# Attention with the tokens normalised on ScalarE, from a shift made on GpSimd, first in each step

## The chip, the core and the metric

The kernel runs on one NeuronCore of a Trainium2 chip. Its engines take their instructions each from a queue of its own, in order, and wait for one another through semaphores: TensorE (PE in the rows; PEld is its loading of weights), VectorE (DVE), ScalarE (ACT), GpSimd (POOL) and SyncE (SP). The metric is the time of one execution on the device in microseconds; of several executions the median is given.

## What is computed

Four sequences of 1024 tokens with 256 features go through a mixture of experts, an attention and the same mixture again, each added to its input after a normalisation without weights:

```python
def _layernorm(x, axis=-1, eps=1e-05):
    m = jnp.mean(x, axis=axis, keepdims=True)
    v = jnp.var(x, axis=axis, keepdims=True)
    return (x - m) / jnp.sqrt(v + eps)
...
Q = x @ WQ.T + bQ
K = (x @ WK.T + bK).reshape(b, t, NG, HS)
V = (x @ WV.T + bV).reshape(b, t, NG, HS)
...
scores = jnp.where(causal[None], -jnp.inf, jnp.einsum('btd,bsd->bts', Q, K))
attn = jax.nn.softmax(scores, axis=-1) / jnp.sqrt(jnp.float32(HS))
Z = jnp.einsum('bts,bsd->btd', attn, V)
return Z @ proj
...
x = x + 0.5 * _L0_ffn_ref(_layernorm(x), ...)
x = x + _L0_attn_ref(_layernorm(x), ...)
x = x + 0.5 * _L0_ffn_ref(_layernorm(x), ...)
```

## The kernel before

All of x stays in SBUF as 32 tiles of 128 tokens. Three phases follow one another: the first mixture of experts, the attention, the second mixture. Every float32 product is made as three products of a high and a low part, so most results are taken out of PSUM twice: ACT copies the high part (names ending in _hi), DVE subtracts it from the value (names ending in _lo).

The weights of query, key, value and projection are folded ahead of the attention into two matrices, a (scores from normalised tokens) and b (values with the projection in them). The attention then runs in 32 **steps** g, one query tile each; here step i of sequence s is g = 8 s + i. In step g each engine goes through a list written by hand, in this order:

- PE: the values of tile g + 1 (`v`), in steps 1 to 4 of a sequence the transposes of the normalised tile g + 4, the transposes of the last step's probabilities, in odd steps `y` (two query tiles times a), in the other steps the transposes of tile g + 4, the scores of tile g over its i + 1 key tiles, and the last step's probabilities times the values (`values`, line 1153). Work per step grows with i.
- ACT: in steps 1 to 4 xt_hi of tile g + 4, then pt_hi of the last step's probabilities, yt_hi, v_hi, in the other steps xt_hi, and last the exponentials of step g.
- DVE: in steps 1 to 4 xt_lo, the residual of an earlier step and pt_lo, then the value with its bias, the maximum and the exponent's bias, the normalisation of tile g + 5 (`normalise`, lines 948 to 953; in odd steps 1 and 3 before the maximum), yt_lo, the reciprocal, and `statistics` of tile g + 6 (lines 941 to 946), which leaves mean and variance in mv. Steps 5 to 7 and 0 begin with the value and pt_lo.
- POOL: v_lo of tile g + 1 (line 859), then `rstd_of` tile g + 6 (lines 846 to 855): variance plus epsilon, to the power of -1/2, each with a wait for the one before.

So a tile is measured by DVE in step g, gets its factor from POOL, is normalised by DVE in step g + 1, transposed by PE in step g + 2, and taken up by ACT and DVE as xt_hi and xt_lo. xn, mv and rstd have two buffers each. The values of step g - 1 wait for pt_lo, pt_lo for pt_hi, pt_hi for the transposes of the probabilities, and these for the exponentials.

Of the kernel before, what the change touches and what calls it, by code (L numbers as in the profile page):

```python
# [27 lines left out]
ALU = mybir.AluOpType  # L28
ACT = mybir.ActivationFunctionType
AX = mybir.AxisListType  # L30

P = 128
# [6 lines left out]
CT = 4  # L39
# [9 lines left out]
def need(eng, sem, value):  # L49

    if isinstance(value, int) and value <= 0:
        return
    eng.wait_ge(sem, value)
# [32 lines left out]
def as_f32(ap):  # L86
    return ap.bitcast(F32)
# [172 lines left out]
def moe_phase(nc, name, x, consts, w, banks, prep, warm, load=None, store=None, fold=None, after=None):  # L260
# [5 lines left out]
    with ExitStack() as ctx:  # L266
# [76 lines left out]
        @block.gpsimd  # L343
        def _(pool):
            if load is not None:

                nc.gpsimd.memset(warm["in"], 0.0).then_inc(warm["set"], 1)
                nc.gpsimd.memset(consts["eps"][:, :], EPS).then_inc(prep.consts_set, 1)
                nc.gpsimd.memset(consts["mhalf"][:, :], -0.5).then_inc(prep.consts_set, 1)
                pool.wait_ge(prep.consts_set, 2)  # L350
                prep.rstd_of(pool, 0)
                prep.rstd_of(pool, 1)
                prep.token_weights(pool, 0, None)
            with pool.Fori(2, CHUNKS) as c:
                prep.rstd_of(pool, c)
                prep.token_weights(pool, c - 1, wb_made)
            prep.token_weights(pool, CHUNKS - 1, wb_made)
            if load is not None:

                pool.wait_ge(att_in, 16 * 9)  # L360
                for i, total in enumerate((load["attn"]["wq"][0], load["attn"]["proj"][0])):
                    flat = total.rearrange("p g d -> p (g d)")
                    pool.wait_ge(rep_in[i], 16 * (R - 1))
                    for r in range(R - 1):
                        nc.gpsimd.tensor_tensor(flat, flat, repeats[r], ALU.add).then_inc(folded, 1)
                        pool.wait_ge(folded, i * (R - 1) + r + 1)
                bq = load["attn"]["bq"][0]
                for r in range(1, R):
                    nc.gpsimd.tensor_tensor(bq[:, 0, :], bq[:, 0, :], bq[:, r, :], ALU.add).then_inc(folded, 1)
                    pool.wait_ge(folded, 2 * (R - 1) + r)  # L370

                nc.gpsimd.tensor_copy(fold.aw["wk"][:, :, D], load["attn"]["bk"][0]).then_inc(folded, 1)
                after.rstd_of(pool, 0)
# [376 lines left out]
def attention_phase(nc, x, consts, fold, banks, warm, first, prep):  # L750
# [9 lines left out]
    STEPS = B * QT  # L760
    AHEAD = CT
# [14 lines left out]
    with ExitStack() as ctx:  # L776
        def sb(n, shape, dt=F32):
            return ctx.enter_context(nc.sbuf_tensor(f"att_{n}", shape, dt))

        def sem(n):  # L780
            return ctx.enter_context(nc.semaphore(f"att_{n}"))

        stats, mv = sb("stats", [P, 2, 6]), sb("mv", [P, 2, 2])
        veps, rstd = sb("veps", [P, 2]), sb("rstd", [P, 2])
        xn = sb("xn", [P, 2, D])
        xt_hi, xt_lo = sb("xt_hi", [P, RING, KD, CN], F32R), sb("xt_lo", [P, RING, KD, CN], F32R)
        yt_hi, yt_lo = sb("yt_hi", [P, 2, KD, 2 * P], F32R), sb("yt_lo", [P, 2, KD, 2 * P], F32R)
# [3 lines left out]
        neg_max, bias = sb("neg_max", [P, 2]), sb("bias", [P, 2])  # L791
# [32 lines left out]
        prep_banks = [prep_bank, before_ps(STEPS - 2)]  # L824

        stats_made, stats_done, rstd_done, xn_done = (sem(n) for n in ("stats_made", "stats_done", "rstd_done", "xn_done"))
        pstep = sem("pstep")
        t_made, xt_hi_done, xt_lo_done = sem("t_made"), sem("xt_hi_done"), sem("xt_lo_done")
        y_made, y_hi_done, y_lo_done = sem("y_made"), sem("y_hi_done"), sem("y_lo_done")
        v_made, shift_done, v_f_done = sem("v_made"), sem("shift_done"), sem("v_f_done")  # L830
# [5 lines left out]
        def early(g):  # L836

            return 0 < g % QT <= CT
# [5 lines left out]
        @block.gpsimd  # L844
        def _(pool):
            def rstd_of(t):

                n = t - CT
                pool.wait_ge(stats_done, n + 1)
                nc.gpsimd.tensor_tensor(veps[:, n % 2:n % 2 + 1], mv[:, n % 2, 1:2], consts["eps"][:, 0:1],  # L850
                                        ALU.add).then_inc(pstep, 1)
                pool.wait_ge(pstep, n + 1)
                need(pool, xn_done, n - 1)
                nc.gpsimd.tensor_tensor(rstd[:, n % 2:n % 2 + 1], veps[:, n % 2:n % 2 + 1], consts["mhalf"][:, 0:1],
                                        ALU.pow).then_inc(rstd_done, 1)

            def v_low(t):
                pool.wait_ge(v_hi_done, t + 1)
                nc.gpsimd.tensor_tensor(v_lo[:, t % VR, :], v_f[:, t % 2, :], as_f32(v_hi[:, t % VR, :]),
                                        ALU.subtract).then_inc(v_done, 1)  # L860

            rstd_of(CT)
            v_low(0)
            rstd_of(CT + 1)
            for g in range(STEPS - 1):
                v_low(g + 1)
                if g + AHEAD + 2 < STEPS:
                    rstd_of(g + AHEAD + 2)
                if g == STEPS - CT:
                    prep.rstd_of(pool, 0)  # L870
            prep.rstd_of(pool, 1)
            prep.token_weights(pool, 0, None)

        @block.scalar
        def _(act):
            def xt_high(t):
                four, cols = place(t)
                act.wait_ge(t_made, t - CT + 1)
                nc.scalar.activation(xt_hi[:, four, :, cols], t_ps(t).rearrange("p (k c) -> p k c", k=KD),
                                     ACT.Copy).then_inc(xt_hi_done, 1)  # L880

            def y_high(p):
                act.wait_ge(y_made, p + 1)
                for m in range(KD):
                    last = nc.scalar.activation(yt_hi[:, p % 2, m, :], y_ps(p, m), ACT.Identity,
                                                bias=y_bias[:, m:m + 1])
                last.then_inc(y_hi_done, 1)
# [21 lines left out]
                nc.scalar.activation(xt_hi[:, 0, :, half], bank, ACT.Copy).then_inc(first.xt_hi_done, 1)  # L909
            v_high(0)  # L910
            y_high(0)

            for g in range(STEPS + 1):
                if g == STEPS - 1:
                    prep.logits_out(act, 0, prep_bank)
                if early(g) and g + AHEAD < STEPS:
                    xt_high(g + AHEAD)
                if g > 0:
                    for r in range(groups[(g - 1) % QT]):
                        pt_high(g - 1, r)  # L920
                if not early(g):
                    if g + 1 < STEPS:
                        v_high(g + 1)
                    if g == STEPS - 1:
                        prep.pair_weights(act, 0)
                if g % 2 and g + 1 < STEPS:
                    y_high((g + 1) // 2)
                if early(g):
                    v_high(g + 1)
                elif g + AHEAD < STEPS:  # L930
                    xt_high(g + AHEAD)
                if g == STEPS - 2:
                    for k in range(KD):
                        prep.xt_high(act, 0, 0, k, prep_banks[k])
                if g < STEPS:
                    exps(g)
# [3 lines left out]
        def _(dve):  # L940
            def statistics(t):
# [2 lines left out]
                nc.vector.bn_stats(stats[:, n % 2, :], x[:, t, :]).then_inc(stats_made, 1)  # L944
                dve.wait_ge(stats_made, n + 1)
                nc.vector.bn_aggr(mv[:, n % 2, :], stats[:, n % 2, :]).then_inc(stats_done, 1)

            def normalise(t):
                n = t - CT
                dve.wait_ge(rstd_done, n + 1)  # L950
                need(dve, t_made, n - 1)
                nc.vector.tensor_scalar(xn[:, n % 2, :], x[:, t, :], mv[:, n % 2, 0:1], rstd[:, n % 2:n % 2 + 1],
                                        ALU.subtract, ALU.mult).then_inc(xn_done, 1)

            def xt_low(t):
                four, cols = place(t)
# [53 lines left out]
            for n, (half, bank) in enumerate(firsts):  # L1010
                dve.wait_ge(first.xt_hi_done, n + 1)
                nc.vector.tensor_tensor(xt_lo[:, 0, :, half], bank, as_f32(xt_hi[:, 0, :, half]),
                                        ALU.subtract).then_inc(first.xt_lo_done, 1)
            normalise(CT)
            statistics(CT + 1)
            v_value(0)
            y_low(0)
# [1 line left out]
            for g in range(STEPS + 1):  # L1019
# [8 lines left out]
                    for r in range(groups[(g - 1) % QT]):  # L1028
                        pt_low(g - 1, r)

                before_scores = early(g) and g % 2
                if early(g):
                    v_value(g + 1)
                if before_scores and g + AHEAD + 1 < STEPS:
                    normalise(g + AHEAD + 1)
                if g == STEPS - CT:
                    prep.statistics(dve, 0)
                if g == STEPS - CT + 1:
# [5 lines left out]
                if short:  # L1044
                    maximum(g)
                    exp_bias(g)
                if not before_scores and g + AHEAD + 1 < STEPS:
                    normalise(g + AHEAD + 1)
                if g % 2 and g + 1 < STEPS:
                    y_low((g + 1) // 2)  # L1050
                if not early(g) and g + AHEAD < STEPS:
# [137 lines left out]
def build(nc, a, out):  # L1189

    with ExitStack() as ctx:
        def sb(n, shape, dt=F32):
            return ctx.enter_context(nc.sbuf_tensor(n, shape, dt))
        x = sb("x", [P, TILES, D])
# [1 line left out]
            "ident": sb("ident", [P, P]),  # L1196
            "iota": sb("iota", [P, CT * E]),
            "mhalf": sb("mhalf", [P, CT]),
            "eps": sb("eps", [P, CT]),
            "ident_b": sb("ident_b", [P, P], BF16), "mask_b": sb("mask_b", [P, P], BF16),  # L1200
        }
        w = {
# [32 lines left out]
        def sem(n):  # L1235
            return ctx.enter_context(nc.semaphore(n))
# [49 lines left out]
```

## Time and profile before

| | us |
|---|---|
| median of 3 runs (676.0 to 677.41) | 676.25 |
| the profiled execution | 676.83 |
| its span, first to last instruction | 675.0 |
| PE busy | 648.6 (96%) |
| DVE busy | 453.3 (67%) |
| ACT busy | 238.6 (35%) |
| POOL busy | 111.1 (16%) |

The attention lies between about 253 and 449 us of the span. The granted clock of TensorE is 1.000 over the whole of it. A row of the timeline gives the start, the duration, the engine, the line, what is written from what, and in brackets how long the engine stood idle before and whose result ended that. Rows of one engine overlap a little, since an instruction's duration holds its end in the pipeline. A busy PE is not a PE at its peak, and what an engine is worth at some place is read from who waits for it there.

### The profile page before, as it was taken

The numbers are of one execution on the slowest core, as the hardware profiler recorded it, in microseconds if no ns is written. First come the engines' busy times: TensorE is split into PE (matmuls) and PEld (weight loads), VectorE is DVE, ScalarE is ACT, GpSimd is POOL, SyncE is SP. The second block draws the span as 40 slices with busy tenths as digits, with TensorE's granted clock in tenths as the row PEclk, the third lists the DMA queues.
The fourth block names the chain that finished last, engine by engine and source line by source line (L and its number), as shares of the span: only waits on it lengthen the run. The fifth ranks groups of instructions, "written<-read, shape, count | busy, mean of one in ns | idle before, by whom it ended". The sixth has DMA issues, their size and how long they took to land. (4 is left out here: it accounts for less than half of the span.)

```text
span 675.0 us, 11436 instructions
## 1 busy us (share of the span) xinstructions
PE 648.6 (96%) x4032; PEld 560.8 (83%) x4032; DVE 453.3 (67%) x1294; ACT 238.6 (35%) x513; POOL 111.1 (16%) x187
## 2 busy tenths in 40 slices
PE   3999999999998997999999999989999999999998
PEld 2778978889787897899998997877888878888787
DVE  5786766766657446877777768757675666756553
ACT  3433242332423223444444444433233332333321
POOL 2111010110105403312223212101010110101100
PEclk9999999999999999999999999999999999999999
DMA  7470000000002000000000000000000000000001
GB/s 240 155 222 2 1 0 0 0 0 0 0 0 72 24 1 0 2 1 1 1 1 1 1 1 1 1 1 1 32 1 32 0 31 31 0 32 0 32 1 64
DMA packets 16456, 16.67 MB, mean 25 GB/s; under 512 B 1696, under 2 KB 15904, under 8 KB 16416
## 3 DMA queue, kind: packets, MB, share of 16 engines
q1 hardware_dynamic: 14640, 13.78, 6.4%
q10 hardware_dynamic: 1776, 2.38, 1.0%
q8 instruction: 22, 0.36, 0.2%
q14 instruction: 18, 0.15, 0.1%
HBM read 11.96 MB, written 4.19 MB: 24 GB/s over the span
## 5 line engine op out<-in xcount | busy, mean ns | idle before, releaser
L466 DVE TENSOR_TENSOR moe_gu<-moe_sg,s 128x512 f32<-128x512 f32 x96 | 65.7, 685 | 89.8 <-PE s L566 50.7
L566 PE MATMUL s<-xt_hi,gu_hi 128*128 128x512 f32 x384 | 124.7, 406 | 0.8 <-PEq L776 0.8
L566 PE MATMUL s<-xt_lo,gu_hi 128*128 128x512 f32 x384 | 121.0, 396 | 0.0
L566 PE MATMUL s<-xt_hi,gu_lo 128*128 128x512 f32 x384 | 120.9, 396 | 0.0
L401 ACT ACTIVATE moe_h_hi<-moe_hid 128x512 fp32r<-128x512 f32 x96 | 60.7, 632 | 159.7 <-DVE moe_hid L472 158.8
L590 PE MATMUL q<-dn_hi,moe_h_hi 128*128 128x256 f32 x384 | 109.6, 285 | 1.4 <-DVE moe_h_lo L477 1.2
L590 PE MATMUL q<-dn_hi,moe_h_lo 128*128 128x256 f32 x384 | 107.3, 279 | 0.0
L590 PE MATMUL q<-dn_lo,moe_h_hi 128*128 128x256 f32 x384 | 107.1, 279 | 0.0
L566 PEld LDWEIGHTS s<-xt_lo,gu_hi 128*128 128x128 f32 x384 | 72.3, 188 | 17.7
L566 PEld LDWEIGHTS s<-xt_hi,gu_lo 128*128 128x128 f32 x384 | 72.3, 188 | 17.7
L566 PEld LDWEIGHTS s<-xt_hi,gu_hi 128*128 128x128 f32 x384 | 68.9, 189 | 16.5 <-issue 1.3
L397 ACT ACTIVATE moe_sg<-s 128x512 f32<-128x512 f32 x96 | 56.5, 588 | 69.2 <-PE s L566 67.8
L590 PEld LDWEIGHTS q<-dn_hi,moe_h_hi 128*128 128x128 f32 x384 | 72.2, 188 | 2.7 <-DVE moe_h_lo L477 1.6
L477 DVE TENSOR_TENSOR moe_h_lo<-moe_hid,moe_h_hi 128x512 fp32r<-128x512 f32 x96 | 68.8, 717 | 6.6 <-ACT moe_h_hi L401 6.1
L590 PEld LDWEIGHTS q<-dn_lo,moe_h_hi 128*128 128x128 f32 x384 | 72.3, 188 | 0.6
L590 PEld LDWEIGHTS q<-dn_hi,moe_h_lo 128*128 128x128 f32 x384 | 72.2, 188 | 0.0
L472 DVE TENSOR_TENSOR moe_hid<-moe_gu,q 128x512 f32<-128x512 f32 x96 | 65.4, 682 | 1.9
L482 DVE TENSOR_TENSOR x<-q,x 128x256 f32 (+1 forms) x64 | 27.1, 423 | 50.4 <-PE q L590 49.7
L1153 PE MATMUL q<-att_v_hi,att_pt_hi 128*128 128x256 f32 x144 | 43.2, 300 | 2.5 <-DVE att_pt_lo L995 2.3
L126 POOL TENSOR_TENSOR veps<-mv,eps 128x4 f32<-128x4 f32 x17 | 4.0, 236 | 235.5 <-DVE mv L178 235.5
L897 ACT ACTIVATE att_prob<-s,att_bias 128x128 f32<-128x128 f32 (+7 forms) x32 | 23.7, 741 | 52.3 <-DVE att_bias L987 52.3
L1153 PE MATMUL q<-att_v_lo,att_pt_hi 128*128 128x256 f32 x144 | 40.6, 282 | 0.0
(140 smaller groups left out, 1068.4 us busy)
## 6 DMA issues: line engine op xcount, KB each, us to landing
x<-in_x SPq DMA_DIRECT2D x8, 512.0 KB, 3.6
out<-x SPq DMA_DIRECT2D x7, 512.0 KB, 2.9
moe_raw_gu<-in_wq SPq DMA_DIRECT2D x3, 512.0 KB, 7.6
moe_raw_gu<-in_proj SPq DMA_DIRECT2D x3, 512.0 KB, 5.0
moe_raw_gu<-in_w_gate ACTq DMA_DIRECT2D x2, 384.0 KB, 4.9
moe_raw_gu<-in_w_up ACTq DMA_DIRECT2D x2, 384.0 KB, 6.3
moe_raw_dn<-in_w_down ACTq DMA_DIRECT2D x1, 768.0 KB, 9.3
wq<-in_wq SPq DMA_DIRECT2D x1, 512.0 KB, 3.9
```

Of the source, the lines that this page charges most:

```text
L126: nc.gpsimd.tensor_tensor(buf["veps"][:, :], buf["mv"][:, :, 1], self.consts["eps"][:, :], ALU.add).then_inc(self.pstep, 1)
L397: nc.scalar.activation(sg[:, fb % 2, :], gate_ps[fb % 2], ACT.Silu).then_inc(silu_done, 1)
L401: nc.scalar.activation(h_hi[:, par, fb, :], hid[:, fb % 2, :], ACT.Copy).then_inc(hi_done, 1)
L466: nc.vector.tensor_tensor(gu[:, fb % 2, :], sg[:, fb % 2, :], up_ps[fb % 2], ALU.mult).then_inc(gu_done, 1)
L472: nc.vector.tensor_tensor(hid[:, fb % 2, :], gu[:, fb % 2, :], wb_ps, ALU.mult).then_inc(hid_done, 1)
L477: nc.vector.tensor_tensor(h_lo[:, par, fb, :], hid[:, fb % 2, :], as_f32(h_hi[:, par, fb, :]), ALU.subtract).then_inc(lo_done, 1)
L482: nc.vector.tensor_tensor(x[:, c * CT + k, :], dn_ps[k % 2][:, 0:D], x[:, c * CT + k, :], ALU.add).then_inc(dn_free, 1)
L566: last = nc.tensor.matmul(out, w[a][:, k, block_of], b[:, par, k, :], start=i == 0, stop=i == len(terms) - 1)
L590: last = nc.tensor.matmul(dn_ps[t % 2][:, 0:D], a[:, par, fb, t * P:(t + 1) * P], w[b][:, fb, :], start=i == 0, stop=i == len(terms) - 1)
L897: nc.scalar.activation(prob[:, g % 2, 0:n], s_ps[g % 2][:, 0:n], ACT.Exp, bias=bias[:, g % 2:g % 2 + 1], accum_out=total[:, g % 2:g % 2 + ...
L1153: last = nc.tensor.matmul(pv_ps, p[:, k, :], w[:, slot, :], start=k + m == 0, stop=k == i and m == 2)
```

## The change

The normalisation of the attention's tiles 4 to 31 goes from DVE to ACT. DVE made (x - mean) * rstd in one instruction with two operands per row. ACT makes x * rstd + shift in one instruction, and the shift, 0 - mean * rstd, is made by POOL in two more instructions behind the power, each with a wait for the one before; `rstd_done`, on which the normalisation waits, is now raised by the last of them. ACT does the normalisation of tile g + 5 as the first thing in step g, ahead of xt_hi and pt_hi. DVE's two places for it are gone. A column of zeros is set at the beginning of the program. The normalisations of the mixtures of experts stay on DVE.

```diff
@@ gpsimd, rstd_of(t)
                 nc.gpsimd.tensor_tensor(rstd[:, n % 2:n % 2 + 1], veps[:, n % 2:n % 2 + 1], consts["mhalf"][:, 0:1],
-                                        ALU.pow).then_inc(rstd_done, 1)
+                                        ALU.pow).then_inc(rstd_made, 1)
+                pool.wait_ge(rstd_made, n + 1)
+                one = slice(n % 2, n % 2 + 1)
+                nc.gpsimd.tensor_tensor(mean_scaled[:, one], mv[:, n % 2, 0:1], rstd[:, one],
+                                        ALU.mult).then_inc(mean_done, 1)
+                pool.wait_ge(mean_done, n + 1)
+                nc.gpsimd.tensor_tensor(shift_in[:, one], consts["zero"][:, 0:1], mean_scaled[:, one],
+                                        ALU.subtract).then_inc(rstd_done, 1)
@@ scalar
+            def normalise(t):
+                n = t - CT
+                act.wait_ge(rstd_done, n + 1)
+                need(act, t_made, n - 1)
+                nc.scalar.activation(xn[:, n % 2, :], x[:, t, :], ACT.Identity, bias=shift_in[:, n % 2:n % 2 + 1],
+                                     scale=rstd[:, n % 2:n % 2 + 1]).then_inc(xn_done, 1)
...
             v_high(0)
             y_high(0)
+            normalise(CT)
 
             for g in range(STEPS + 1):
+                if g + AHEAD + 1 < STEPS:
+                    normalise(g + AHEAD + 1)
@@ vector
-            def normalise(t):
-                n = t - CT
-                dve.wait_ge(rstd_done, n + 1)
-                need(dve, t_made, n - 1)
-                nc.vector.tensor_scalar(xn[:, n % 2, :], x[:, t, :], mv[:, n % 2, 0:1], rstd[:, n % 2:n % 2 + 1],
-                                        ALU.subtract, ALU.mult).then_inc(xn_done, 1)
...
-            normalise(CT)
             statistics(CT + 1)
...
-                before_scores = early(g) and g % 2
                 if early(g):
                     v_value(g + 1)
-                if before_scores and g + AHEAD + 1 < STEPS:
-                    normalise(g + AHEAD + 1)
...
-                if not before_scores and g + AHEAD + 1 < STEPS:
-                    normalise(g + AHEAD + 1)
```

On ACT, from the exponentials of step 1 of sequence 1 (128x256) to those of step 2 (128x384), before and then after:

```order
L897 ACTIVATE att_prob,att_total<-s,att_bias 128x256 [waits att_inv_done,att_bias_done]
L879 ACTIVATE att_xt_hi<-s 128x2x128 [waits att_t_made]
L904 ACTIVATE att_pt_hi<-q 128x256 [waits att_pt_made]
L891 ACTIVATE att_v_hi<-att_v_f 128x256 [waits att_v_f_done]
L897 ACTIVATE att_prob,att_total<-s,att_bias 128x384 [waits att_inv_done,att_bias_done]
```

```order
L913 ACTIVATE att_prob,att_total<-s,att_bias 128x256 [waits att_inv_done,att_bias_done]
L889 ACTIVATE att_xn<-x,att_shift_in,att_rstd 128x256 [waits att_t_made,att_rstd_done]
L895 ACTIVATE att_xt_hi<-s 128x2x128 [waits att_t_made]
L920 ACTIVATE att_pt_hi<-q 128x256 [waits att_pt_made]
L907 ACTIVATE att_v_hi<-att_v_f 128x256 [waits att_v_f_done]
L913 ACTIVATE att_prob,att_total<-s,att_bias 128x384 [waits att_inv_done,att_bias_done]
```

The normalisation of tile 15 stands between the exponentials and the step's xt_hi and pt_hi, which it held no place near before.

On DVE in the same step 2, from pt_lo to the next step's first instruction, before and then after:

```order
L995 TENSOR_TENSOR att_pt_lo<-q,att_pt_hi 128x256 [waits att_pt_hi_done]
L972 TENSOR_TENSOR att_shift<-q,v_bias 128x1 [waits att_v_done,att_v_made]
L974 TENSOR_TENSOR att_v_f<-q,v_bias 128x256
L980 TENSOR_REDUCE att_neg_max<-s 128x1 [waits att_s_made]
L987 TENSOR_SCALAR att_bias<-att_neg_max,att_shift 128x1 [waits att_shift_done,att_max_done]
L952 TENSOR_SCALAR att_xn<-x,att_mv,att_rstd 128x256 [waits att_t_made,att_rstd_done]
L1001 RECIPROCAL att_inv<-att_total 128x1 [waits att_exp_done]
L944 BN_STATS att_stats<-x 128x6 [waits att_rstd_done]
L946 BN_AGGR att_mv<-att_stats 128x2 [waits att_stats_made]
L958 TENSOR_TENSOR att_xt_lo<-q,att_xt_hi 128x2x128 [waits att_xt_hi_done]
```

```order
L1007 TENSOR_TENSOR att_pt_lo<-q,att_pt_hi 128x256 [waits att_pt_hi_done]
L984 TENSOR_TENSOR att_shift<-q,v_bias 128x1 [waits att_v_done,att_v_made]
L986 TENSOR_TENSOR att_v_f<-q,v_bias 128x256
L992 TENSOR_REDUCE att_neg_max<-s 128x1 [waits att_s_made]
L999 TENSOR_SCALAR att_bias<-att_neg_max,att_shift 128x1 [waits att_shift_done,att_max_done]
L1013 RECIPROCAL att_inv<-att_total 128x1 [waits att_exp_done]
L963 BN_STATS att_stats<-x 128x6 [waits att_rstd_done]
L965 BN_AGGR att_mv<-att_stats 128x2 [waits att_stats_made]
L970 TENSOR_TENSOR att_xt_lo<-q,att_xt_hi 128x2x128 [waits att_xt_hi_done]
```

The normalisation between the bias and the reciprocal is gone; the rest keeps its order. On POOL the two new rows stand directly behind the power, as the diff shows.

## Rows read from the trace of the kernel before

**Rows 1.** Busy time by stretch: us, engine busy (instructions), granted clock, DMA, GB/s

```profile
256.00:258.00 2.00, 0.43 (x3) 0.43 (x4) 1.75 (x4) 1.08 (x2) 0.74 (x2) 1.00 0.00 0
315.00:330.00 15.00, 14.55 (x107) 13.14 (x106) 12.47 (x40) 7.04 (x19) 5.12 (x11) 1.00 0.01 2
```

**Rows 2.** Waits, 250 to 450 us: who for whom, us in total, times, longest

```profile
PE q L1153 <- DVE att_pt_lo L995: 2.3, 5, 1.1
```

**Rows 3.** Groups of instructions, 253 to 449 us: count, busy us, mean ns, idle before

```profile
L952 DVE TENSOR_SCALAR att_xn<-x,att_mv,att_rstd 128x256 f32<-128x256 f32 x28 | 14.1, 504 | 0.0
...
L891 ACT ACTIVATE att_v_hi<-att_v_f 128x256 fp32r<-128x256 f32 x32 | 13.4, 418 | 13.5 <-DVE att_v_f L974 13.5
```

**Rows 4.** Timeline of POOL, sequence 1, end of step 1

```profile
315.11 0.19 POOL L850 TENSOR_TENSOR att_veps<-att_mv,eps 128x1 f32<-128x1 f32 x1 [1.03 <-DVE att_mv L946]
315.38 0.54 POOL L854 TENSOR_TENSOR att_rstd<-att_veps,mhalf 128x1 f32<-128x1 f32 x1
```

**Rows 5.** Timeline of DVE, sequence 1, end of step 1 to step 3

```profile
314.85 0.18 DVE L946 BATCH_NORM_AGGREGATE att_mv<-att_stats 128x2 f32<-128x6 f32 x1
...
315.64 0.41 DVE L995 TENSOR_TENSOR att_pt_lo<-q,att_pt_hi 128x256 fp32r<-128x256 f32 x1
...
316.37 0.55 DVE L980 TENSOR_REDUCE att_neg_max<-s 128x1 f32<-128x384 f32 x1
316.95 0.27 DVE L987 TENSOR_SCALAR att_bias<-att_neg_max,att_shift 128x1 f32<-128x1 f32 x1
317.15 0.72 DVE L952 TENSOR_SCALAR att_xn<-x,att_mv,att_rstd 128x256 f32<-128x256 f32 x1
317.79 0.15 DVE L1001 RECIPROCAL att_inv<-att_total 128x1 f32<-128x1 f32 x1
...
318.30 0.18 DVE L946 BATCH_NORM_AGGREGATE att_mv<-att_stats 128x2 f32<-128x6 f32 x1
318.88 0.42 DVE L958 TENSOR_TENSOR att_xt_lo<-q,att_xt_hi 128x256 fp32r<-128x256 f32 x1 [0.40 <-ACT att_xt_hi L879]
...
319.61 0.55 DVE L995 TENSOR_TENSOR att_pt_lo<-q,att_pt_hi 128x384 fp32r<-128x384 f32 x1
...
321.68 0.69 DVE L980 TENSOR_REDUCE att_neg_max<-s 128x1 f32<-128x512 f32 x1 [0.81 <-PE s L1128]
...
322.60 0.87 DVE L964 SCALAR_TENSOR_TENSOR att_yt_lo<-s,y_bias,att_yt_hi 128x256 fp32r<-128x256 f32 x2
```

**Rows 6.** Timeline of ACT, sequence 1, steps 2 and 3

```profile
314.25 0.38 ACT L879 ACTIVATE att_xt_hi<-s 128x256 fp32r<-128x256 f32 x1
...
318.46 0.38 ACT L879 ACTIVATE att_xt_hi<-q 128x256 fp32r<-128x256 f32 x1 [0.53 <-PE q L1088]
318.79 0.49 ACT L904 ACTIVATE att_pt_hi<-q 128x384 fp32r<-128x384 f32 x1
```

**Rows 7.** Timeline of PE, sequence 1, steps 2 to 4

```profile
316.20 0.36 PE L1153 MATMUL q<-att_v_hi,att_pt_hi 128*128 128x256 f32 x1 [0.33 <-DVE att_pt_lo L995]
...
317.00 0.41 PE L1074 MATMUL q<-b_hi,att_xt_hi 128*128 128x258 f32 x2
...
322.60 0.41 PE L1074 MATMUL q<-b_hi,att_xt_hi 128*128 128x258 f32 x2
...
326.19 0.36 PE L1153 MATMUL q<-att_v_hi,att_pt_hi 128*128 128x256 f32 x1
...
327.71 0.41 PE L1074 MATMUL q<-b_hi,att_xt_hi 128*128 128x258 f32 x2
```

**Rows 8.** Timeline of all engines, sequence 1, beginning of step 0

```profile
303.25 0.18 DVE L946 BATCH_NORM_AGGREGATE att_mv<-att_stats 128x2 f32<-128x6 f32 x1
...
305.03 0.60 ACT L904 ACTIVATE att_pt_hi<-q 128x512 fp32r<-128x512 f32 x1 [0.97 <-PE q L1140]
```

**Rows 9.** Timelines of DVE and PE, sequence 0, steps 0 and 2

```profile
264.53 0.18 DVE L946 BATCH_NORM_AGGREGATE att_mv<-att_stats 128x2 f32<-128x6 f32 x1
...
270.16 0.36 PE L1153 MATMUL q<-att_v_hi,att_pt_hi 128*128 128x256 f32 x1 [0.32 <-DVE att_pt_lo L995]
```

More of the change, by code:

```diff
@@ L349, in _ @@
                 nc.gpsimd.memset(consts["mhalf"][:, :], -0.5).then_inc(prep.consts_set, 1)
-                pool.wait_ge(prep.consts_set, 2)
+                nc.gpsimd.memset(consts["zero"][:, :], 0.0).then_inc(prep.consts_set, 1)
+                pool.wait_ge(prep.consts_set, 3)
                 prep.rstd_of(pool, 0)
@@ L784, in attention_phase @@
         veps, rstd = sb("veps", [P, 2]), sb("rstd", [P, 2])
+        mean_scaled, shift_in = sb("mean_scaled", [P, 2]), sb("shift_in", [P, 2])
         xn = sb("xn", [P, 2, D])
@@ L826, in attention_phase @@
         stats_made, stats_done, rstd_done, xn_done = (sem(n) for n in ("stats_made", "stats_done", "rstd_done", "xn_done"))
-        pstep = sem("pstep")
+        pstep, rstd_made, mean_done = sem("pstep"), sem("rstd_made"), sem("mean_done")
         t_made, xt_hi_done, xt_lo_done = sem("t_made"), sem("xt_hi_done"), sem("xt_lo_done")
@@ L1198, in build @@
             "mhalf": sb("mhalf", [P, CT]),
-            "eps": sb("eps", [P, CT]),
+            "eps": sb("eps", [P, CT]), "zero": sb("zero", [P, 1]),
             "ident_b": sb("ident_b", [P, P], BF16), "mask_b": sb("mask_b", [P, P], BF16),
```

## The prediction

> **What bounds the kernel now.** I read the busy time by stretch first. In the short steps of a sequence (315 to 330 us) the matrix engine PE is busy 14.55 of 15.00 us, the vector engine DVE 12.47, the scalar engine ACT 7.04 and GpSimd (POOL) 5.12 [rows 1]. So PE sets the pace, DVE is close behind it, and ACT looks free. Next I read the list of waits: the largest wait of PE on DVE in the attention is for pt_lo, 2.3 us in five pieces [rows 2]. That is little, so work moved off DVE can gain little; what matters is whether the move makes a new wait for pt_lo. Last I read the four engines' rows in order of time through step 2 of sequence 1, which shows who hands what to whom.
>
> **What the edit removes.** DVE loses 28 normalisations, 14.1 us in all, 0.50 on average [rows 3]. In step 2 one of them stands between the bias and the reciprocal and holds DVE from 317.15 to 317.79, 0.64 us [rows 5].
>
> **What it adds, and where that stands.** ACT gets 28 scaled copies of 128x256. The nearest row is ACT's copy of the same shape from and to SBUF, 0.418 us [rows 3]; 28 times that is 11.7 us on an engine with over half its time idle. That alone would be hidden. GpSimd gets a product and a difference per tile, each of one column and each behind a wait for the one before. And the copy is now the first thing that ACT does in a step: behind it on ACT's queue stand the step's xt_hi and pt_hi, and behind pt_hi stand pt_lo on DVE and the product with the values on PE.
>
> The copy waits for GpSimd, GpSimd for DVE's mean and variance (mv), and DVE makes mv at the end of the step before. In step 2 of sequence 1 mv starts at 314.85 and ends at 315.03, while ACT already began xt_hi at 314.25 [rows 5, 6]. So ACT will stand still with pt_hi in its queue. Before, mv had until the middle of the step; now it has no time at all.
>
> **The length of the new chain**, from the end of mv:
> - GpSimd: 0.08 until it starts (315.03 to 315.11), 0.27 for the variance plus epsilon with its gap (315.11 to 315.38), the power 0.54 and a gap of 0.08 [rows 4]; then the product 0.19 + 0.08 and the difference 0.19, and 0.08 until ACT starts. For the two new operations no row exists. They are bounded below by nothing, above by the power's 0.54 each; I take 0.19, that of the other one-column tensor operation in [rows 4]. Sum 1.51.
> - ACT: the copy, after which the next instruction starts 0.33 later, as pt_hi starts 0.33 after xt_hi (318.46, 318.79) [rows 6]. Then xt_hi 0.38, and 0.04 until DVE's xt_lo starts (318.84 to 318.88) [rows 5, 6]. Sum 0.75.
> - DVE: from xt_lo to pt_lo 0.73 (318.88 to 319.61) [rows 5].
> So pt_lo starts 2.99 us after mv. With its 0.41, and 0.15 until PE starts (316.05 to 316.20) [rows 5, 7], the values start 3.55 us after mv.
>
> **The chain closes into a loop**, since the same step's DVE queue makes the next mv: from pt_lo to the bias 1.31 (315.64 to 316.95), from the bias to the end of mv 1.53 less the 0.64 of the normalisation that is gone, 0.89 [rows 5]. One turn in step 2 takes 2.99 + 1.31 + 0.89 = 5.19 us. In step 3 pt_lo and the maximum have a block more (0.14 each, 0.41 to 0.55 and 0.55 to 0.69), and yt_lo, 0.87 less an overlap of 0.08, stands ahead of mv: 5.19 + 0.28 + 0.79 = 6.26, against 5.60 on PE (317.00 to 322.60). Step 4 has one block more and no yt_lo: 5.19 + 0.56 = 5.75, against 5.11 (322.60 to 327.71) [rows 5, 7].
>
> **Step by step through sequence 1.**
> - Step 0: mv ends at 303.43, so ACT's copy starts at 304.94 and pt_hi at 305.27 instead of 305.03 [rows 8]; PE already waits for this pt_lo in such steps [rows 2]: 0.24 late.
> - Step 1: PE works through eight tiles of the values of the long step before; ACT's copy lies beside that and costs nothing. All stays 0.24 late.
> - Step 2: mv at 315.03 + 0.24 = 315.27; the values start at 318.82 instead of 316.20: 2.62 late [rows 5, 7].
> - Step 3: mv at 315.27 + 5.19 = 320.46. The values start 3.55 + 0.14 later, at 324.15; three tiles of 0.38 (1.52 for four, 326.19 to 327.71) end at 325.29 where they ended at 322.60: 2.69 late.
> - Step 4: mv at 320.46 + 6.26 = 326.72. The values start 3.55 + 0.28 later, at 330.55, and end 1.52 later, at 332.07, where they ended at 327.71: 4.36 late [rows 7].
> - Steps 5 to 7: with six to eight tiles of scores ahead of the values on PE, ACT's wait of 1.5 us lies under PE's work. I cost them at nothing; if that cover were missing, each would add up to the chain's 1.51.
> A full sequence costs **4.36 us**.
>
> Sequences 2 and 3 repeat the rows of sequence 1. Sequence 0 has no long step ahead of it, so its step 1 is in the loop too. There mv ended at 264.71, now 0.32 sooner without the normalisation ahead of it: 264.39 [rows 9]. One turn of step 1 is 5.19 less a block in pt_lo and maximum (0.28) and without a residual row (some 0.4, an estimate from the 0.73 between xt_lo and pt_lo), plus 0.79 for yt_lo, 5.3: mv at 269.7, the values of step 2 at 273.25 instead of 270.16 [rows 9]. That is 3.09 late where sequence 1 is 2.62, 0.47 more: 4.83. Sequence 3 has no tile left to normalise from step 3 on, so it stops at 2.62; the early xn lets PE's transposes of step 3 start a little sooner, and I take 2.5.
>
> Sum: 4.83 + 4.36 + 4.36 + 2.5 = **16.05 us**. On the profiled execution that makes a span of 675.0 + 16.05 = 691.05, and 1.83 around it as before (676.83 less 675.0): 692.9. The median of the runs shown, 676.25, is 0.58 below that execution: 676.25 + 16.05 = **692.3 us**.
>
> The bounds of the unknown GpSimd operations: at nothing, each turn is 0.54 shorter; eleven turns count (four in sequence 0, three in each of two, one in the last), 5.9 us, and the 0.24 of three steps 0 is gone: 692.3 - 6.6 = 685.7. At the power's cost the pair takes 0.70 more in these eleven and in three steps 0: 14 x 0.70 = 9.8, 702.1. A copy on ACT that is 0.1 longer than the row I took adds 1.4. The one-column row is much nearer than the power.
>
> **Rivals.**
> - Faster: DVE is the engine whose results end PE's waits in the short steps, and it is freed of 14.1 us. If ACT took the copy without a wait, PE's 2.3 us for pt_lo could go at best: 674.0. It decides by one point: whether the shift is made before ACT comes to the copy. Speaking for it: DVE is busy 83% of the short steps [rows 1]. Against it: ACT came to xt_hi 0.78 us before mv ended (314.25, 315.03), and 1.51 us of chain follow, so mv would have to be 2.3 us earlier. Chance 0.03. The Trainium skill (Perfetto Trace Analysis, Optimizing Scalar/DVE Operations) says that work which either engine can do may go to ScalarE where VectorE is saturated; by that rule the time would be this rival's. The same page (Optimizing GPSIMD Operations) prefers other engines to GpSimd where possible, which would leave the direction of my forecast.
> - The loop doesn't close: steps 3 and 4 take up the delay because PE's own work there is as long as a turn. The turns exceed it by 0.66 and 0.64 by my sum, so an error of that size on each would do. Then each sequence pays about 2.62 once and sequence 0 3.09: 3 x 2.62 + 3.09 = 10.95, 687.2. Chance 0.12.
> - PE's clock falls because PE now stands still for over two microseconds at a time. It was granted 1.00, its 2.4 GHz level, from 256 to 258 us, where PE worked 0.43 of 2.00 us [rows 1], which speaks against it. If steps 3 and 4 (10.7 us of PE) ran at 1.2 GHz in four sequences, at most 10.7 more each, less the 4.4 of waits that this work would fill: 4 x 6.3 = 25, 717. Chance 0.03. The Trainium skill (TensorE: Matmul & The Clock Gate, HAM oscillation — how this bites in real kernels) describes repeated idle gaps between bursts of matmuls that bring the clock down each time; by that rule it would be 717, and the row above disagrees for one such gap.
> - GpSimd's two operations cost as much as the power: 702.1. Chance 0.05.
> - It does nothing: all is hidden, 676.25. The chain's 1.51 behind an mv that is already late speaks against it. Chance 0.02.
>
> **How the numbers follow.** The forecast and what lies near it (one-column costs a little off) has 0.75. The range of 8 in 10 takes in the second rival and the lower bound, and not the power's cost nor the clock: 686 to 698. A measurement of this kernel can tell about 0.2%, 1.35 us. Faster 0.03, within it 0.02, slower 0.95.
>
> **What would show it.** Right: ACT's waits for GpSimd's shift sum to tens of microseconds; PE's wait for pt_lo rises from 2.3 to some 10 or more, all in steps 1 to 4; mv to mv is 5.2, 6.3 and 5.8 us in steps 2, 3 and 4; the values of step 2 start 3.5 us after mv; the span grows by 4.8, 4.4, 4.4 and 2.5 by sequence; steps 5 to 7 keep their length; the clock stays at 1.00. Wrong: if pt_hi of the short steps isn't behind the copy in time, or the two GpSimd operations are far from 0.19, or PE idles in the long steps too.

## The result, and the profile after

The changed kernel takes **699.96 us** (median of 6 runs, 698.89 to 700.73) where the kernel before, beside it, takes 676.21: a ratio of 1.0334, 95% interval 1.0312 to 1.0357. That is 23.75 us more; 16.05 were forecast, and the time lies outside the range of 686 to 698. The profiled execution took 700.4 us with a span of 698.6.

First the page's line of busy times after. DVE has lost 11 us, and PE's work is the same with 7 us more of busy time:

```profile
PE 655.9 (94%) x4032; PEld 568.7 (81%) x4032; DVE 442.0 (63%) x1266; ACT 250.9 (36%) x541; POOL 122.4 (18%) x244
```

The list of waits after, from 250 to 475 us (who for whom, us in total, times, longest). PE's wait for pt_lo, 2.3 us in [rows 2], is now 19.4, and ACT waits 39.2 us for a shift:

```profile
ACT att_xn L889 <- POOL att_shift_in L863: 39.2, 27, 2.3
DVE att_xt_lo L970 <- ACT att_xt_hi L895: 36.5, 15, 2.7
DVE att_pt_lo L1007 <- ACT att_pt_hi L920: 19.7, 17, 1.6
PE q L1159 <- DVE att_pt_lo L1007: 19.4, 12, 2.8
```

The chain itself, step 2 of sequence 1 after, from the timelines of the four engines, in order of time. These rows answer to [rows 4 to 7]:

```profile
322.22 0.18 DVE L965 BATCH_NORM_AGGREGATE att_mv<-att_stats 128x2 f32<-128x6 f32 x1
322.49 0.19 POOL L852 TENSOR_TENSOR att_veps<-att_mv,eps 128x1 f32<-128x1 f32 x1 [1.04 <-DVE att_mv L965]
322.75 0.55 POOL L856 TENSOR_TENSOR att_rstd<-att_veps,mhalf 128x1 f32<-128x1 f32 x1
323.38 0.19 POOL L860 TENSOR_TENSOR att_mean_scaled<-att_mv,att_rstd 128x1 f32<-128x1 f32 x1
323.65 0.19 POOL L863 TENSOR_TENSOR att_shift_in<-zero,att_mean_scaled 128x1 f32<-128x1 f32 x1
323.87 0.60 ACT L889 ACTIVATE att_xn<-x,att_shift_in,att_rstd 128x256 f32<-128x256 f32 x1 [2.26 <-POOL att_shift_in L863]
324.38 0.36 ACT L895 ACTIVATE att_xt_hi<-s 128x256 fp32r<-128x256 f32 x1
324.64 0.37 ACT L920 ACTIVATE att_pt_hi<-q 128x256 fp32r<-128x256 f32 x1
324.77 0.42 DVE L970 TENSOR_TENSOR att_xt_lo<-s,att_xt_hi 128x256 fp32r<-128x256 f32 x1 [2.37 <-ACT att_xt_hi L895]
325.50 0.41 DVE L1007 TENSOR_TENSOR att_pt_lo<-q,att_pt_hi 128x256 fp32r<-128x256 f32 x1
326.06 0.36 PE L1159 MATMUL q<-att_v_hi,att_pt_hi 128*128 128x256 f32 x1 [2.81 <-DVE att_pt_lo L1007]
327.52 0.18 DVE L965 BATCH_NORM_AGGREGATE att_mv<-att_stats 128x2 f32<-128x6 f32 x1
```

From the end of mv (322.40) to pt_lo are 3.10 us where 2.99 was worked out, to the values 3.66 where it was 3.55, and the turn from mv to mv is 5.30 (322.22 to 327.52) where it was 5.19. The two GpSimd operations take 0.19 each, as taken. The copy on ACT takes 0.60 and releases the next instruction 0.51 later (323.87 to 324.38); 0.33 was taken.

Then PE's rows behind that standstill:

```profile
326.41 0.42 PE L1159 MATMUL q<-att_v_hi,att_pt_lo 128*128 128x256 f32 x1
...
327.26 0.63 PE L1080 MATMUL q<-b_hi,att_xt_hi 128*128 128x258 f32 x2
...
329.92 0.41 PE L1080 MATMUL s<-att_xt_lo,a_hi 128*128 128x256 f32 x2
```

and the busy time by stretch (columns as in [rows 1]; the granted clock stands ahead of the last two numbers):

```profile
323.00:326.00 3.00, 0.25 (x3) 0.10 (x1) 1.23 (x5) 1.14 (x3) 0.68 (x3) 1.00 0.00 0
326.00:327.00 1.00, 0.94 (x5) 0.97 (x6) 0.96 (x3) 0.42 (x1) 0.16 (x1) 0.66 0.00 0
327.00:328.00 1.00, 1.00 (x7) 1.00 (x6) 0.67 (x4) 0.67 (x2) 0.76 (x2) 0.50 0.00 0
328.00:329.00 1.00, 1.00 (x7) 1.00 (x7) 0.00 (x0) 0.00 (x0) 0.80 (x3) 0.50 0.00 0
329.00:330.00 1.00, 1.00 (x7) 1.00 (x6) 0.00 (x0) 0.84 (x3) 0.13 (x1) 0.63 0.00 0
330.00:331.00 1.00, 1.00 (x10) 1.00 (x9) 0.94 (x3) 0.41 (x2) 0.00 (x0) 1.00 0.00 0
340.00:341.00 1.00, 1.00 (x11) 1.00 (x10) 0.93 (x6) 0.58 (x1) 0.61 (x1) 1.00 0.07 16
428.00:437.00 9.00, 7.49 (x35) 7.18 (x35) 4.05 (x13) 3.50 (x10) 0.73 (x1) 0.62 0.01 2
```

PE stood still for 2.81 us, and then worked at a granted clock of 0.50, its 1.2 GHz level: the matmul of line 1080 took 0.63 us where it takes 0.41 in [rows 7]. The four stretches from 326 to 330 lack 0.34, 0.50, 0.50 and 0.37 of full clock; at half speed that is a low stretch of 2 x 1.71 = 3.4 us. The same happens in step 2 of every sequence, for 3.4 us in sequences 0 to 2 and 6.8 in sequence 3 (9.00 us at 0.62: 2 x 0.38 x 9); why it was twice as long there was not tested. Behind the standstills of step 4, 1.64 us, the clock stays at 1.00 (340 to 341).

Where the time came in, by the start of GpSimd's first operation (veps) for the first tile that it takes in the attention, for the tile measured in step 4 of sequences 0, 1 and 2, and for the first of the second mixture (line 126). The third kernel is the second experiment below, in which the clock holds:

| mark (start, us) | before | after | clock held |
|---|---|---|---|
| attention begins | 256.93 | 257.72 | 256.71 |
| sequence 0, step 4 | 282.52 | 289.24 | 287.15 |
| sequence 1, step 4 | 328.57 | 341.07 | 337.85 |
| sequence 2, step 4 | 374.58 | 392.69 | 388.56 |
| second mixture | 419.80 | 443.48 | 436.70 |

From mark to mark the kernel after lost 5.93, 5.78, 5.61 and 5.57 us, 22.89 in all. The 0.79 at the beginning lies in the first mixture, where the kernels do the same; the granted clock was 0.97 from 200 to 254 us of this execution. A mean clock lowered by as much or more is on record for some executions of most kernels here, the one before among them; where that blurs a comparison, executions at a clock of 1.00 are compared below. The dip isn't what took the time out of the range: three of the six executions have a mean clock of 0.988 where the profiled one has 0.985, and took 698.89 to 699.59.

### The profile page after: what moved, and what is told of

Same layout as the page of the kernel before. It is cut to its first block and busy times, and to the rows that moved or that the text cites. A ratio compares the mean times of both kernels' runs of the same rounds, so it can differ in the third digit from the quotient of the medians.

```text
span 698.6 us, 11493 instructions
## 1 busy us (share of the span) xinstructions
PE 655.9 (94%) x4032; PEld 568.7 (81%) x4032; DVE 442.0 (63%) x1266; ACT 250.9 (36%) x541; POOL 122.4 (18%) x244
## 5 line engine op out<-in xcount | busy, mean ns | idle before, releaser
L1159 PE MATMUL q<-att_v_hi,att_pt_hi 128*128 128x256 f32 x144 | 44.0, 305 | 19.4 <-DVE att_pt_lo L1007 19.4
L1159 PEld LDWEIGHTS q<-att_v_hi,att_pt_hi 128*128 128x128 f32 x144 | 28.3, 196 | 20.8 <-DVE x L1018 16.9
L1159 PE MATMUL q<-att_v_hi,att_pt_lo 128*128 128x256 f32 x144 | 41.5, 288 | 0.0
```

What stands on the lines that cost most here:

```text
L1159: last = nc.tensor.matmul(pv_ps, p[:, k, :], w[:, slot, :], start=k + m == 0, stop=k == i and m == 2)
```

## The experiments

Two things were to be told apart: the loop through GpSimd, which the prediction summed to 16 us, and the clock, which it had put aside.

**1. The loop, by the copy's place.** In the changed kernel the copy goes from the head of ACT's step to just ahead of the exponentials:

```diff
             for g in range(STEPS + 1):
-                if g + AHEAD + 1 < STEPS:
-                    normalise(g + AHEAD + 1)
...
+                if g + AHEAD + 1 < STEPS:
+                    normalise(g + AHEAD + 1)
                 if g < STEPS:
                     exps(g)
```

> The changed kernel with one move: ACT does the copy just ahead of the step's exponentials instead of first in the step; the two GpSimd operations and the 28 copies on ACT stay. Theory of the loop (mv, shift, copy, pt_hi, pt_lo and the next mv close a loop in the short steps, and the clock falls in its standstills): the loop is open, the time is back within 2 us of the kernel before (674 to 678), the granted clock 1.00. Rival (the added instructions themselves cost, the copy 0.60 us on ACT and the two operations on GpSimd): the time stays above 690, since all of them are still there.

Measured: 675.21 us against 676.08, ratio 0.9981 (0.9968 to 0.9995). ACT's timeline in step 2 of sequence 1:

```profile
313.73 0.38 ACT L895 ACTIVATE att_xt_hi<-s 128x256 fp32r<-128x256 f32 x1
314.16 0.38 ACT L920 ACTIVATE att_pt_hi<-q 128x256 fp32r<-128x256 f32 x1
315.88 0.42 ACT L907 ACTIVATE att_v_hi<-att_v_f 128x256 fp32r<-128x256 f32 x1 [1.34 <-DVE att_v_f L986]
316.21 0.59 ACT L889 ACTIVATE att_xn<-x,att_shift_in,att_rstd 128x256 f32<-128x256 f32 x1
316.70 0.56 ACT L913 ACTIVATE att_prob<-s,att_bias 128x384 f32<-128x384 f32 x1
```

And the list of waits, 250 to 475 us:

```profile
PE q L1159 <- DVE att_pt_lo L1007: 2.4, 5, 1.1
```

The same copy with the same shift waits for nothing, and PE's wait for pt_lo is back at 2.4 us. So neither the engine nor the two GpSimd operations cost the time: the place does.

**2. The clock alone.** The changed kernel, with 16 matmuls into an unread part of PSUM after the scores of step 2, where PE has nothing to do:

```diff
                 scores(g)
+                if g % QT == 2:
+                    for _ in range(16):
+                        nc.tensor.matmul(s_ps[g % 2][:, CN:CN + D], b_hi[:, 0, 0:P], b_hi[:, 0, 0:D],
+                                         start=True, stop=True)
                 if g > 0:
                     values(g - 1)
```

> The changed kernel with 16 products whose result nobody reads on PE between the scores and the values of step 2 of each sequence, some 1.9 us inside the 2.8 us for which PE stands still there; all else the same. Theory that the excess over the forecast is the clock, which fell to 1.2 GHz behind just these standstills: the clock stays at 1.00, the time falls by 4 to 7 us, to 693 to 696. Rival (the excess is the longer copy and the turns of the loop, and the low clock lies beside waits): 699 to 701, since the loop is untouched.

Measured: 693.73 us, ratio 1.0264 (1.0247 to 1.0281): 6.23 less than the 699.96 without the 16 matmuls. PE's timeline in step 2, then the stretch behind it:

```profile
320.97 2.15 PE L1191 MATMUL s<-b_hi 128*128 128x256 f32 x16
323.97 0.36 PE L1159 MATMUL q<-att_v_hi,att_pt_hi 128*128 128x256 f32 x1 [0.85 <-DVE att_pt_lo L1007]
```

```profile
323.00:326.00 3.00, 2.15 (x18) 1.93 (x17) 2.54 (x10) 1.09 (x3) 0.97 (x3) 1.00 0.00 0
326.00:330.00 4.00, 3.77 (x27) 3.23 (x26) 2.03 (x6) 2.30 (x6) 0.88 (x3) 1.00 0.00 0
```

With the standstill filled the clock stays at 1.00, although PE was given more work. What is left, 17.65 us over the kernel before, is the loop. In the table it is 4.85, 4.65, 4.70 and 2.92 by sequence, 17.1 in all, and the turns of sequence 1 are 5.30, 6.33 and 5.83 us (mv at 320.13, 325.43, 331.76 and 337.59). The clock's own share in the attention is 22.89 - 17.12 = 5.8 us: 1.1, 1.1, 0.9 and 2.7 by sequence.

**3. The loop, by its other end.** The copy stays first, but DVE and GpSimd take each tile's statistics and factor one step earlier:

```diff
             rstd_of(CT + 1)
+            rstd_of(CT + 2)
...
-                if g + AHEAD + 2 < STEPS:
-                    rstd_of(g + AHEAD + 2)
+                if g + AHEAD + 3 < STEPS:
+                    rstd_of(g + AHEAD + 3)
@@ vector: statistics(CT + 2), statistics(g + AHEAD + 3) likewise
```

> The changed kernel with the copy still first in each step, but mean and variance, and so the shift, made one step sooner (statistics of tile g + 7 in step g). Theory of the loop: ACT finds the shift ready, its waits for GpSimd go from 39 us to under 3, the time is 675 to 680 and the clock 1.00; if the copy ahead of pt_hi costs a little, it does so in the steps 0 only. Rival (the copy's 0.5 us ahead of xt_hi and pt_hi is what delays the short steps): 0.5 us in some 14 steps stays, 683 or more.

Measured: 675.49 us, ratio 0.9988 (0.9979 to 0.9998). ACT's wait for the shift, 39.2 us in 27 pieces, is one of 0.8 (the copy's line in this kernel is 890):

```profile
L890 ACT ACTIVATE att_xn<-x,att_shift_in,att_rstd x28: 587/590/601, 261.7 to 406.4; 128x256 f32<-128x256 f32 x28
its engine sat idle before it (us, times) until:
  POOL att_shift_in L863: 0.8, 1
```

Being first on ACT is harmless, too, when what it waits for is a step old. The loss needs both: the first place, and an input made at the end of the step before.

**4. The loop's length, with the clock as it comes.** The two GpSimd operations left out, the bias a column of zeros:

```diff
-                                        ALU.pow).then_inc(rstd_made, 1)
...
+                                        ALU.pow).then_inc(rstd_done, 1)
@@ scalar, normalise
-                ... ACT.Identity, bias=shift_in[:, n % 2:n % 2 + 1],
+                ... ACT.Identity, bias=consts["zero"][:, 0:1],
```

> The changed kernel without GpSimd's product and difference (the shift is a column of zeros, so the mean isn't taken off). If each microsecond of the chain counts once per closed turn: the chain is 0.53 shorter in 11 to 14 turns, 5.9 to 7.4 us, and PE stands still 2.3 instead of 2.8 us in step 2, so part or all of the clock's loss may go too: 687 to 694. Rival (GpSimd's operations aren't on the path, ACT's copy is): 699 to 701.

Measured: 690.71 us, ratio 1.0218 (1.0201 to 1.0235). By itself this mixes a shorter loop with another clock, so it was repeated with the standstill filled.

**5. The loop's length, with the clock held.** As in 4, with 12 unread matmuls in step 2.

> The changed kernel without GpSimd's product and difference (the mean isn't taken off) and with 12 unread products on PE in the standstill of step 2, so that the clock holds. Measures the chain by itself, against the run with the filled standstill (693.7): 0.53 us less in 11 closed turns, or in 14 with the three steps 0: 686.3 to 687.9, clock 1.00. Rival (what the run without the two operations gained, 9.25 us, is all chain): 684.5.

Measured: 687.74 us, ratio 1.018 (1.0134 to 1.0226). Two of the four executions have a mean clock below 1.00; in the profiled one of them the dip lies ahead of the attention. The two at 1.00 took 687.0 and 687.2, against 693.48 to 693.86 for the three such executions of experiment 2. The chain without the two operations costs 6.5 us less; the prediction's lower bound had priced them at 6.6. In the timeline of GpSimd the turns are 4.75, 6.01 and 5.29 us (veps at 319.08, 323.83, 329.84 and 335.13), 0.55, 0.32 and 0.54 shorter than in experiment 2: what stands in the loop is paid for again in every turn, as long as the loop outlasts PE's own work of the step. In step 3 it no longer does so here: PE doesn't wait for pt_lo, and DVE's maximum starts 0.03 after PE's last product for the scores (327.33, 327.36).

**6. The GpSimd operations alone.** The kernel before, with the product and the difference made and not used, `rstd_done` raised behind them:

```diff
+                pool.wait_ge(rstd_made, n + 1)
+                nc.gpsimd.tensor_tensor(mean_scaled[:, one], mv[:, n % 2, 0:1], rstd[:, one],
+                                        ALU.mult).then_inc(mean_done, 1)
+                pool.wait_ge(mean_done, n + 1)
+                nc.gpsimd.tensor_tensor(shift_in[:, one], consts["zero"][:, 0:1], mean_scaled[:, one],
+                                        ALU.subtract).then_inc(rstd_done, 1)
```

> The kernel before, its normalisation on DVE and in its old places, with the change's two operations added on GpSimd ahead of the release (their result isn't used). Theory of the loop: the factor has until the middle of the step there, so 0.53 us more are hidden: 675.5 to 677. Rival (the two operations cost wherever they stand): some 0.5 us in 11 or more steps, 681 or more.

Measured: 676.30 us against 676.31, ratio 0.9997 (0.9987 to 1.0006). Groups of instructions in the attention (columns as in [rows 3]):

```profile
L863 POOL TENSOR_TENSOR att_shift_in<-zero,att_mean_scaled 128x1 f32<-128x1 f32 x28 | 5.3, 190 | 2.2
L860 POOL TENSOR_TENSOR att_mean_scaled<-att_mv,att_rstd 128x1 f32<-128x1 f32 x28 | 5.3, 189 | 2.2
```

The 10.6 us of GpSimd cost nothing where nobody at the head of a queue waits for them, and 6.5 where ACT does.

**7. The long steps.** The copy first in steps 5, 6, 7 and 0, ahead of the exponentials in steps 1 to 4:

```diff
-                if g + AHEAD + 1 < STEPS:
+                if not early(g) and g + AHEAD + 1 < STEPS:
                     normalise(g + AHEAD + 1)
...
+                if early(g) and g + AHEAD + 1 < STEPS:
+                    normalise(g + AHEAD + 1)
```

> The changed kernel with the copy first in steps 5, 6, 7 and 0 of each sequence, and just ahead of the exponentials in steps 1 to 4. Theory of the loop: it is open where PE's steps are short, and the wait of 1.5 us in steps 5 to 7 lies under PE's work; only step 0 keeps some 0.3 us, three times: 675 to 677.5, clock 1.00. Rival (each step that begins with the copy pays for it): 28 - 13 steps are still as in the change, half of the 24 us stays, 686 or more.

Measured: 676.36 us, ratio 0.9999 (0.9972 to 1.0026). ACT still waits for the shift in those steps, 12.3 us:

```profile
  POOL att_shift_in L863: 12.3, 13
```

Steps 5 to 7 pay nothing for that: from one start of PE's product for the next tile's values, its first work in a step, to the next, they take 7.10, 6.37 and 8.52 us in sequence 1, as in experiment 1 (7.08, 6.37 and 8.52). Step 0 does pay. Its start and its end in sequence 1, before and then with this edit, are 5.79 and 6.13 us apart:

```profile
303.65 0.41 PE L1074 MATMUL q<-b_hi,att_xt_hi 128*128 128x258 f32 x2
...
309.44 0.41 PE L1074 MATMUL q<-b_hi,att_xt_hi 128*128 128x258 f32 x2
```

```profile
302.62 0.40 PE L1082 MATMUL q<-b_hi,att_xt_hi 128*128 128x258 f32 x2
...
308.75 0.40 PE L1082 MATMUL q<-b_hi,att_xt_hi 128*128 128x258 f32 x2
```

That comes three times, 1.0 us in all. The total is level because as much is gained elsewhere: step 3 takes 5.41 us where the kernel before takes 5.60, in every sequence about 0.2 less, and step 1 of sequence 0 4.15 for 4.38. Experiment 1 has the same gains (5.40 and 4.16) and not the loss (5.78 in step 0).

**8. The copy's own price.** Experiment 2 with a constant scale of 1.0 in place of the factor per row:

```diff
-                                     scale=rstd[:, n % 2:n % 2 + 1]).then_inc(xn_done, 1)
+                                     scale=1.0).then_inc(xn_done, 1)
```

> The changed kernel with the standstill of step 2 filled by 16 unread products and with a constant 1.0 as the scale of ACT's copy (the factor of the normalisation is left out); the shift and its waits stay. If the scale per row makes the copy 0.60 instead of the 0.42 us taken: the copy is 0.42, 0.18 less in 11 to 14 turns, 2.0 to 2.5 us less than with the scale (693.7): 691.2 to 691.8. Rival (this function from SBUF takes 0.60 whatever its scale): 693.5 to 694.

Measured: 694.77 us, ratio 1.0277 (1.0237 to 1.0316). Three of its four executions have a mean clock below 1.00, in the profiled one from a dip ahead of the attention. The one at 1.00 took 692.64: between the two times that were expected, and 1.0 less than the middle one of the three such executions of experiment 2 (693.61). The turns are 5.21, 6.25 and 5.73 us, 0.08 to 0.10 shorter. The profile tells the size, the changed kernel's line first (least, median and largest ns), then this one's:

```profile
L889 ACT ACTIVATE att_xn<-x,att_shift_in,att_rstd x28: 597/601/603, 261.5 to 427.3; 128x256 f32<-128x256 f32 x28
```

```profile
L889 ACT ACTIVATE att_xn<-x,att_shift_in x28: 507/509/512, 261.5 to 423.0; 128x256 f32<-128x256 f32 x28
```

The scale per row makes 0.09 of the 0.18 us by which the copy exceeds the row it was taken from. Two groups of the kernel before, in the attention, show where the other half comes from (columns as in [rows 3]):

```profile
L885 ACT ACTIVATE att_yt_hi<-s,y_bias 128x256 fp32r<-128x256 f32 x32 | 13.4, 471 | 11.1 <-PE s L1074 11.1
L904 ACT ACTIVATE att_pt_hi<-q 128x256 fp32r<-128x256 f32 x8 | 3.0, 381 | 0.5
```

Both read 128x256 from PSUM and write the same type. yt_hi is, like the new copy, an Identity with a bias per row, and takes 0.09 us more than pt_hi, which is a Copy without one. As an estimate from these rows, 0.418 + 0.09 makes 0.51, the time measured here with the scale constant. Whether the function or its bias makes the 0.09 is not shown.

**9. A version better than both?** Late copy and early statistics together, beside the late copy again:

> The changed kernel with both cures at once: the copy stands just ahead of the exponentials, and the statistics are taken one step earlier, so that the copy neither opens ScalarE's step nor waits for a shift of its own step. If the loop through GpSimd was the whole loss, either cure alone already takes it away (675.2 and 675.5 us were measured) and both together give no more: 674.8 to 676 us, a ratio to the kernel before of 0.998 to 1.000. The rival, that each cure leaves a part of the wait that the other removes, and that VectorE's 28 shorter turns then show: 672 to 674 us.

> The copy just ahead of the exponentials once more, beside the kernel with both cures on one chip. If the 0.19% measured for it is its own, the ratio comes out at 0.997 to 0.9995 again; if it was chance, at 0.9995 to 1.001.

Measured: 675.04 us, ratio 0.9973 (0.9959 to 0.9987), and 675.4, ratio 0.9982 (0.9956 to 1.0008), both against 676.68. Among executions at a clock of 1.00 the medians are 675.04, 675.18 and 676.37 for before. What the early statistics add to the late copy, 0.14 us, can't be told from nothing. All 12 executions with both lie below the fastest of the 23 before (675.41 at most, 675.69 at least), so moving the work to ACT is worth about 1.2 to 1.3 us, 0.2%, once it waits for nothing: at the edge of what can be told here.

## Why the prediction came out as it did

- **The loop** was right in place and kind. With the clock held it costs 17.1 us by the marks where 16.05 were summed: 4.85, 4.65, 4.70 and 2.92 by sequence against 4.83, 4.36, 4.36 and 2.5. That sequence 0 looks exact is luck of the marks, which follow DVE's work and not PE's: by the steps' starts on PE, as in experiment 7, the same 17.1 divide into 5.15, 4.68, 4.70 and 2.57, and each of the three full sequences lies 0.32 to 0.34 over its forecast. Its turns of 5.30, 6.33 and 5.83 us against 5.19, 6.26 and 5.75 also settle the rival in which the loop doesn't close (10.95 us).
- **The copy** was mis-sized. It was taken as ACT's copy of the same shape, 0.418, with the next instruction 0.33 later; it took 0.60 and 0.51. Half of that excess is the scale per row (experiment 8). The other half could have been read ahead of the change: the copy taken is a Copy without a bias, and yt_hi, an Identity with a bias per row, already took 0.09 more than a Copy of its shape. In step 2 GpSimd's part was 1.47 for 1.51 and xt_hi's 0.39 for 0.42, so the turn grew by 0.11. By the prediction's own bound, 0.1 more per copy, that adds 1.4; the measured excess of the loop is 1.1.
- **"The clock stays at 1.00" failed.** The sum had it at nothing, and the rival a chance of 0.03. It fell in step 2 of each sequence, and experiment 2 gives its price: 5.8 us in the attention. This is what took the time out of the range: 693.73 with the clock held lies within it. The row that spoke against a fall, 0.43 us of work in two us at the attention's beginning, is as good as it was: after the change, PE stands still 2.14 us there, and the clock holds. It was a shorter standstill than the 2.81 that came, and one row from the edge of a phase was too little for a chance of 0.03. The rival itself had the mechanism and four times the price: it took steps 3 and 4 whole at 1.2 GHz, 25 us, where the rows show 3.4 us in three sequences and 6.8 in one. The Trainium skill (TensorE: Matmul & The Clock Gate, HAM oscillation — how this bites in real kernels) describes idle gaps between bursts of matmuls that bring the clock down each time: the trace after agrees with it four times out of four, behind gaps of 2.8 us, and not with its use in the prediction, where it was set against one gap of another length.
- **GpSimd's 0.19** was right, and the rival at the power's price (702.1) falls with it, though its time is the nearest of all to the result. Experiment 5 gives what the two operations cost inside the loop, 6.5 us.
- **Steps 5 to 7 at nothing** was right: with the clock held they take 7.02, 6.37 and 8.53 us in sequence 1, where the kernel before takes 7.08, 6.34 and 8.54. In step 0 pt_hi starts 1.98 us after the end of mv (310.44, 312.42) instead of 1.60: 0.38 late, where 0.24 was taken with the shorter copy. PE's step 0 is 0.35 longer (6.14 for 5.79).
- **The faster rival** named its point of decision rightly: whether the shift is there when ACT comes to the copy. Where it is (experiments 1, 3 and 9) the change gains 0.6 to 1.3 us of the 2.3, by executions at a clock of 1.00. The Trainium skill (Perfetto Trace Analysis, Optimizing Scalar/DVE Operations) says that offloading to ScalarE may make sense where VectorE is saturated; these three runs agree in sign, and the change as it stands doesn't.

## What to carry to other kernels

An instruction moved to an idle engine is paid for by its place in that engine's queue: look at what is made last in the step before, and never open a step with a wait for it. Where the wait's end leads back to its own beginning, sum one whole turn and compare it with the bounding engine's work; every tenth of a microsecond in the turn comes back each time that the turn is the longer of the two. And when a change makes TensorE stand still for microseconds in the middle of work, price the clock as well, from rows with standstills of that length, or leave room for it in the range.

## What was not expected of the hardware

- Standstills of one length need not end alike. In experiment 4 PE stands still for 2.26 to 2.28 us in step 2 of all four sequences; the clock fell in sequences 1 and 2 alone. Two stretches behind such standstills, of sequence 0 and of sequence 1:

```profile
274.00:277.00 3.00, 3.00 (x23) 2.72 (x22) 1.18 (x4) 2.17 (x7) 0.74 (x3) 1.00 0.00 0
...
322.00:325.00 3.00, 3.00 (x17) 3.00 (x16) 1.10 (x6) 1.80 (x6) 1.46 (x3) 0.52 0.00 0
```

- More work on PE made the kernel faster: 16 unread matmuls, 2.15 us in each sequence, took 6.2 us off the time, 5.8 of it in the attention.
- ACT's Identity of 128x256 float32 with a scale and a bias per row takes 0.60 us, and 0.51 with a constant scale, where its copy to fp32r takes 0.42 [rows 3].
